# Two batches share 512-column matmuls in a two-layer transformer kernel

**Profiler page.** The page is one execution under the profiler, slowest core; times in us unless marked ns, Lnnn a source line. Parts: engine busy times, 40 slices in busy tenths (PEclk is TensorE's granted clock), DMA queues, the critical chain, the costliest instruction groups (busy, mean ns, idle before and its releaser), DMA issues.

```text
span 251.8 us, 6727 instructions
## 1 busy us (share of the span) xinstructions
PE 239.2 (95%) x2398; PEld 216.6 (86%) x2398; DVE 197.1 (78%) x591; ACT 159.8 (63%) x290; POOL 169.5 (67%) x226
## 2 busy tenths in 40 slices
PE   8898999999999999999999999989989999999991
PEld 8797898878789889999999997676678998999980
DVE  2459995968967576997989999999998619866674
ACT  4583169297788979637654367847797963655451
POOL 8584031837876762979929349887877975965663
PEclk9999999999999999999999999999999999999997
DMA  5967767773132342244555024464001000010003
GB/s 152 261 172 201 182 183 210 214 178 127 51 122 84 97 156 88 83 129 146 166 172 144 3 64 118 141 187 132 4 4 45 0 4 0 3 42 1 3 0 125
DMA packets 23312, 26.39 MB, mean 105 GB/s; under 512 B 3184, under 2 KB 18288, under 8 KB 23280
## 3 DMA queue, kind: packets, MB, share of 16 engines
q1 hardware_dynamic: 23136, 25.71, 35.8%
q10 hardware_dynamic: 144, 0.26, 0.4%
HBM read 12.20 MB, written 1.05 MB: 53 GB/s over the span
## 4 chain that ended last, share of the span: by engine, by line
PE 73%; DVE 7%; DMA 7%; ACT 4%; issue 4%; SPq 2%; POOL 2%; POOLq 0%; ACTq 0%; DVEq 0%
PE psum L566 10%; PE psum L567 9%; PE psum L568 9%; PE psum L741 6%; PE psum L742 6%; PE psum L686 5%; PE psum L661 5%; DMA x<-x_nat 3%; PE psum L775 3%; PE psum L776 2%; PE psum L629 2%; PE psum L689 2%; PE psum L664 2%; PE psum L633 2%; DMA k_stack<-k_part 2%
## 5 line engine op out<-in xcount | busy, mean ns | idle before, releaser
L857 ACT ACTIVATE probs<-psum 128x768 f32<-128x768 f32 x64 | 48.8, 808 | 12.4 <-PE psum L664 10.3
L1264 POOL TENSOR_TENSOR hidden<-hf,hidden 128x512 fp32r<-128x512 f32 x24 | 31.3, 1310 | 16.1 <-ACT hidden L899 16.0
L1224 POOL TENSOR_SCALAR_AFFINE_SELECT probs<-probs 128x512 f32<-128x512 f32 x48 | 30.9, 654 | 11.0 <-ACT probs L857 10.3
L1009 DVE TENSOR_REDUCE block_max<-psum 128x6 f32<-128x768 f32 x32 | 28.6, 944 | 2.6 <-PE psum L633 2.5
L661 PE MATMUL psum<-q_stack,k_stack 98*128 98x256 bf16 x128 | 28.3, 275 | 1.8 <-ACT probs L857 1.4
L1109 DVE SCALAR_TENSOR_TENSOR hf<-th,psum 128x512 f32<-128x512 f32 x28 | 19.1, 681 | 12.1 <-ACT th L888 4.3
L1020 DVE CUSTOM_DVE_ANT_0 masked<-psum,mask 128x256 bf16<-128x256 f32 x64 | 26.5, 415 | 1.3 <-issue 0.7
L566 PE MATMUL psum<-xT_hi,gu_hi 128*128 128x256 f32 x88 | 25.5, 289 | 0.0
L567 PE MATMUL psum<-xT_lo,gu_hi 128*128 128x256 f32 x88 | 24.9, 283 | 0.0
L568 PE MATMUL psum<-xT_hi,gu_lo 128*128 128x256 f32 x88 | 24.9, 283 | 0.0
L664 PE MATMUL psum<-q_stack,k_stack 98*128 98x128 bf16 x128 | 24.6, 218 | 0.0
(11 more groups left out here) (168 smaller groups left out, 897.6 us busy)
## 6 DMA issues: line engine op xcount, KB each, us to landing
q_stack<-q_part SPq DMA_DIRECT2D x48, 128.0 KB, 2.8
k_stack<-k_part SPq DMA_DIRECT2D x48, 128.0 KB, 2.5
raw<-f SPq DMA_DIRECT2D x24, 256.0 KB, 2.8
raw<-a SPq DMA_DIRECT2D x8, 256.0 KB, 4.1
raw<-f0gu SPq DMA_DIRECT2D x4, 352.0 KB, 4.5
x<-x_nat SPq DMA_DIRECT2D x4, 256.0 KB, 6.6
raw<-f0dn SPq DMA_DIRECT2D x3, 256.0 KB, 3.8
out<-x SPq DMA_DIRECT2D x3, 256.0 KB, 2.3
```

The lines of the kernel that those rows point to most:

```text
L857: nc.scalar.activation(probs[(n - 1) % 4][:, :, :], place(key)[:, :, 0:T + P], ACT.Exp, scale=SC).then_inc(exp_done, 1)
L1009: nc.vector.tensor_reduce(block_max[b % 2][:, 2 * i:2 * i + 2, 1:4], both(key)[:, :, 0:3 * P].rearrange("p j (c t) -> p j c t", t=P), mybi ...
L1224: pool.affine_select(out=diag, in_=diag, compare_op=ALU.is_ge, fill=0.0, base=0, pattern=[[0, 2], [0, 2], [1, P]], channel_multiplier=-1). ...
L1264: pool.tensor_tensor(hidden[(n - 1) % NHID][1][:, :, :], hf[n % 2][:, :].rearrange("p (a t) -> p a t", a=2), hidden[(n - 1) % NHID][0][:, ...
```

**Starting point.**

- time, median of 3: 253.19 us
- profiled execution, span: 251.8 us
- TensorE matmuls busy: 239.2 us (95%), 2398 matmuls
- TensorE weight loads busy: 216.6 us (86%)
- VectorE busy: 197.1 us (78%)
- ScalarE busy: 159.8 us (63%)
- GpSimd busy: 169.5 us (67%)
- chain that ended last: TensorE 73%, VectorE 7%, DMA 7%

**Reference program.**

```
x = _layernorm(x + _L0_attn_ref(x, L0_attn_w_project, L0_attn_w_out), axis=-1)
x = _layernorm(x + _L0_ffn_ref(x, L0_ffn_gate_w, L0_ffn_up_w, L0_ffn_down_w, ...), axis=-1)
x = _layernorm(x + _L1_attn_ref(x, L1_attn_Wq, L1_attn_bq, ...), axis=-1)
x = _layernorm(x + _L1_ffn_ref(x, L1_ffn_W_up, L1_ffn_W_gate, L1_ffn_W_down), axis=-1)

# layer 0's FFN (704 inner features); layer 1's has 1024 and weights rounded to three values
g = jnp.einsum('th,ih->ti', xf, gate_w) * gate_s
u = jnp.einsum('th,ih->ti', xf, up_w) * up_s
hdn = jax.nn.silu(g) * u
out = jnp.einsum('ti,hi->th', hdn, down_w) * down_s
```

**Modification.** Pairs of batches are named for two kinds of step. In a pair, one step serves batches 2 and 3: the moving operand is 512 tokens wide. A paired QK step makes one tile of 128 rows of q or k for both batches (four steps 020 to 023 in place of four); a paired GU step makes one tile of inner features, with half of its columns from each batch (layer 0: parts 0 to 5, layer 1: parts 0 to 7). Layer 0's last part holds the 64 inner features left over, gate and up in one tile. The D steps stay apart for each batch, with one tile of inner features each, and read their half of the hidden tile. All five tables of orders and the table of PSUM banks are new. Batches 0 and 1, and layer 1's q and k, keep 256 columns.

```diff
+QK_PAIRS = ((0, 2),)
+GU_PAIRS = ((0, 2), (1, 2))
...
 TENSOR_STEPS = """
...
-    ST:130-1 GU:102-3 ST:132-3 XT:210 D:100-1 ST:134-5 PV:130-1 GU:110 ST:136-7 D:102 O:120 PV:132-3 GU:111-3 XT:220
-    D:103 D:110-1 O:130 D:112-3 GU:120-2 XT:230 GU:123 GU:130-1 D:120-2 GU:132-3 D:123 D:130-3
...
+    XT:210 O:120 D:102 PV:132-3 GU:110 D:103 GU:111 O:130 GU:112 D:110 GU:113 XT:220 XT:230 D:111-2 GU:120-2 D:113
+    GU:123-4 D:120 D:130 GU:125 D:121 D:131 GU:126 D:122 D:132 GU:127 D:123 D:133 D:124 D:134 D:125 D:135 D:126
+    D:136 D:127 D:137
 """
...
 VECTOR_STEPS = """
...
-    UT:121 O:110 TERN:1011 IV:121 GU:102-3 YB:120 XT:210 O:120 UT:130-1 IV:130-1 GU:110-1 YB:130 GU:112-3 XT:220
-    D:100 O:130 D:110 GU:120-1 XT:230 GU:122-3 GU:130-3 D:120 DT:130-1 NT:130-1
...
+    TERN:1010 YB:120 GU:102 TERN:1011 UT:130 GU:103 IV:130 XT:210 O:120 UT:131 IV:131 YB:130 GU:110 D:100 O:130
+    GU:111-2 XT:220 XT:230 GU:113 GU:120-7 D:110 D:120 DT:130-1 NT:130-1
 """
...
+    def group_of(pairs, l, b):
+
+        for first in (b - 1, b):
+            if (l, first) in pairs:
+                return (first, first + 1)
+        return (b,)
+
+    def wide(pairs, l, b):
+        return len(group_of(pairs, l, b)) == 2
...
                 if step == "QK":
...
+                    tok = slice(b * T, (b + len(group)) * T)
+                    for n, j in enumerate(halves):
+                        c = slice(which * D + j * P, which * D + (j + 1) * P)
                         for kt in range(KT):
-                            last = three(o[:, j * T:(j + 1) * T], wa_hi[:, kt, c], wa_lo[:, kt, c],
-                                         xT_hi[:, kt, xcols(b)], xT_lo[:, kt, xcols(b)], kt == 0, kt == KT - 1)
+                            last = three(o[:, n * T:(n + len(group)) * T], wa_hi[:, kt, c], wa_lo[:, kt, c],
+                                         xT_hi[:, kt, tok], xT_lo[:, kt, tok], kt == 0, kt == KT - 1)
...
                 if step == "GU":
+                    group = group_of(GU_PAIRS, l, b)
                     if i == 0:
-                        pe.wait_ge(xT_done, NB + nth("XT", 2 * l, b))
+                        for b_ in group:
+                            pe.wait_ge(xT_done, NB + nth("XT", 2 * l, b_))
...
+                    n = 3 - len(group)
+                    tok = slice(b * T, (b + len(group)) * T)
                     for part in range(2):
-                        for a in range(2):
-                            mt = 2 * i + a
+                        for a in range(n):
+                            mt = n * i + a
                             if l == 0 and mt == FULL0 and part:
-
                                 continue
-                            o = o2[:, part, a * T:(a + 1) * T]
+                            o = (o2 if only_rest(l, b, i) else o2[:, part, :])[:, a * T:(a + len(group)) * T]
                             for kt in range(KT):
-                                x_hi, x_lo = xT_hi[:, kt, xcols(b)], xT_lo[:, kt, xcols(b)]
+                                x_hi, x_lo = xT_hi[:, kt, tok], xT_lo[:, kt, tok]
...
                 if step == "D":
...
+                    group = group_of(GU_PAIRS, l, b)
+                    made = (l, group[0], i)
+                    n = nth("HI", *made)
...
+                    tiles = [(b - group[0], i)] if len(group) == 2 else [(0, 2 * i), (1, 2 * i + 1)]
                     for tt in range(TT):
                         tok = slice(tt * P, (tt + 1) * P)
                         oo = o[:, tt, :]
-                        for a in range(2):
-
-                            kt = 2 * i + a
+                        for a, kt in tiles:
+
...
                 if step == "D":
-                    dve.wait_ge(d_mm, nth("D", l, b, (MT0, MT1)[l] // 2 - 1))
+                    dve.wait_ge(d_mm, nth("D", *last_d(l, b)))
```

More of the change, by code:

```diff
@@ L103 @@
[L103 to L107, removed]
@@ new lines @@
+    S:032 ST:024 V:030 S:033 PV:020-1 S:034-6 XT:000 S:037 ST:025 O:010 ST:026-7 MX:030 GU:000-1 ST:030-1 PV:022-3
+    XT:010 GU:002 ST:032-3 GU:010 PV:030-1 ST:034-5 D:000 ST:036-7 D:001 O:020 D:002 GU:011 PV:032-3 GU:012 D:010
+    TS:100 XT:020 XT:100 O:030 D:011 QK:100-1 D:012 XT:030 TS:101 V:100 GU:020-1 XT:110 GU:022 QK:110 S:100-1
+    QK:111 GU:023 S:102 D:020 GU:024 S:103-4 GU:025 D:030 D:021 D:031 S:105-6 D:022 S:107 D:032 D:023 D:033 D:024
+    D:034 D:025 S:110 MX:100 V:110 S:111 D:035 XT:120 TS:102 ST:100 S:112-3 ST:101 QK:120 XT:130 ST:102 S:114
@@ new lines @@
+    MX:030 IV:020 O:010 GU:000-1 YM:020 UT:021 IV:021 XT:010 YM:021 YB:020 GU:002 UT:030 GU:010 IV:030 HL:002 O:020
+    YM:030 D:000 UT:031 IV:031 YM:031 YB:030 GU:011-2 XT:020 XT:100 O:030 TS:100 HL:012 QK:100 TERN:100 XT:030
+    D:010 TERN:101 QK:101 GU:020 TS:101 XT:110 TERN:102 GU:021-2 TERN:103 QK:110 S:100 QK:111 S:101-2 TERN:104
+    GU:023 TERN:105 S:103 GU:024 S:104-5 GU:025 S:106 HL:025 S:107 D:020 MX:100 S:110 D:030 S:111 XT:120 S:112-3
+    TERN:106 QK:120 XT:130 S:114 QK:121 S:115 QK:130 S:116-7 TERN:107 UT:100 MX:110 QK:131 TS:102 S:120 IV:100
@@ new lines @@
+    LN:110 TERN:102 SPLIT:101 HI:020 TERN:103 HI:021 TERN:104 SPLIT:110 TERN:105 HI:022 TERN:106 HI:023 SPLIT:111
+    HI:024 LN:120 LN:130 ST:100-1 TERN:107 SPLIT:120 ST:102 SPLIT:121 ST:103-4 PREP1:003 SPLIT:130 ST:105-7
+    TERN:108 YM:100 ST:110-1 SPLIT:131 ST:112-3 YM:101 TERN:109 ST:114 YT:100 ST:115 XC:100 ST:116-7 LN:200
+    ST:120-3 XC:110 ST:124 XC:120 ST:125-6 YM:110-1 ST:127 TERN:1010 YT:110 HI:100 ST:130 YM:120 ST:131 TERN:1011
+    YM:121 ST:132-3 LN:210 HI:101 YT:120 ST:134-5 HI:102 YM:130 ST:136-7 HI:103 XC:130 YM:131 LN:220 YT:130 HI:110
@@ L149 @@
+    LN:300 LN:230 HI:111-3 HI:120-7 LN:310 LN:320 LT:130-1
 """
 SYNC_STEPS = """
[L151 to L154, removed]
@@ L157 @@
+    RAW:0028 MID:110-1 LO:111 ML:100 MX:100 RAW:0029 TOP:120 MID:120 RAW:0030 LO:120 TOP:121 LO:121 MID:121 MX:110
+    ML:110 RAW:0031 TOP:130 MID:130 RAW:0032 LO:130 TOP:131 LO:131 MID:131 MX:120 ML:120 RAW:0033 MX:130 ML:130
+    RAW:0034 LN:300 LN:310 LN:320 LT:130-1
 """
 BANKS = """
[7 rows of a table removed]
[7 rows of a table added]
 """
@@ L187, in program @@
     for kind in {q[0] for w in walked for q in w}:
+        if kind == "D":
+            count.update({q: n + 1 for n, q in enumerate(q for q in order if q[0] == kind)})
+            continue
         runs = [[q for q in w if q[0] == kind] for w in walked]
@@ L211, in nb_of, with qk_of, qk_part, gu_steps @@
         return NB * l + b
+    def group_of(pairs, l, b):
[5 more added lines that the diff above has]
+        return len(group_of(pairs, l, b)) == 2
+    def qk_of(l, b, i):
+        g = group_of(QK_PAIRS, l, b)
+        return (l, b, i) if len(g) == 1 else (l, g[0], 2 * i + 1)
+    def qk_part(l, b, i):
+        return (i // 2, (i % 2,)) if wide(QK_PAIRS, l, b) else (i, (0, 1))
+    def gu_steps(l, b):
+        return (MT0, MT1)[l] // (1 if wide(GU_PAIRS, l, b) else 2)
+    def last_gu(l, b):
+        return (l, group_of(GU_PAIRS, l, b)[0], gu_steps(l, b) - 1)
+    def shared_rest(l, b, i):
+        return l == 0 and i == gu_steps(l, b) - 1
+    def only_rest(l, b, i):
+        return wide(GU_PAIRS, l, b) and shared_rest(l, b, i)
+    def hl_count(l, b, i):
+        return len([q for q in pool_order if q[0] == "HI" and q[1:] <= (l, b, i)])
+    def last_d(l, b):
+        return (l, b, gu_steps(l, b) - 1)
+    def d_of(step):
+        _, l, b, i = step
+        return [(l, b_, i) for b_ in group_of(GU_PAIRS, l, b)]
+    first_d = [next(q for q in order if q[0] == "D" and q[1] == l) for l in range(2)]
+    hidden_steps = [q for q in act_order if q[0] == "HI"]
+    assert hidden_steps == sorted(hidden_steps) and order[-1] == ("D",) + last_d(1, NB - 1)
     def users(l, b):
@@ L261, in program @@
         ds_b = sb("ds_b", [P, D])
-        part_of = [[[sb(f"{name}_part{n}_{m}", [P, 2 * T], bf16) for n in range(3)] for name in "qk"] for m in range(2)]
+        parts_all = [[sb(f"{name}_part{n}", [P, 2, 2 * T], bf16) for n in range(3)] for name in "qk"]
         left = [sb(f"{name}_left", [P, 2 * T]) for name in "qk"]
@@ L407, in both, with part_of, part_made, as_made @@
             return psum[:, lo:hi + 1:hi - lo, :]
+        def part_of(l, b, i, part):
+            return parts_all[i][part][:, nb_of(l, b) % 2, :]
+        def part_made(l, b, i, part):
+            if wide(QK_PAIRS, l, b):
+                return parts_all[i // 2][part][:, :, (i % 2) * T:(i % 2 + 1) * T]
+            return part_of(l, b, i, part)
+        def as_made(l, b, a):
+            return a.rearrange("p (m t) -> p m t", m=2) if wide(QK_PAIRS, l, b) else a
+        def stacked_before(l, b, i, part):
+            for b_ in group_of(QK_PAIRS, l, b):
+                for q in batches[max(0, nb_of(l, b_) - 2):max(0, nb_of(l, b_) - 1)]:
+                    yield (q_stacked, k_stacked)[qk_part(l, b, i)[0]][nb_of(*q) % SLOTS][part], stacked_by(*q, part)
+        def gate_of(step):
```

(100 more changed lines are left out.)

109 lines of the change are left out of this document (53 added, 56 removed), and 14 rows, old and new, of the table BANKS.

**Forecast.** The prediction took TensorE to bound the kernel where the change acts: 253.2 - 2.4 (wide matmuls) + 1.6 (tail) + 0.5 (new waits) = 252.9 us, put a little lower at 252.6 us, 8 in 10 between 249.8 and 255.6.

**Outcome.** The edit cost 4.0% of the run time.

The changed kernel takes 262.63 us (median of 4 runs, 262.37 to 262.70) against 252.70 us for the kernel before on the same chip (251.83 to 253.33): a ratio of 1.0398, with a 95% interval of 1.0368 to 1.0428. It is 9.9 us slower. The profiled executions differ by about as much: spans of 260.8 and 251.8 us.

A forecast was written before the change was run, and what follows sets the result against it.

The forecast's parts named there:

- TensorE bounds the kernel where the wide matmuls are: Layer 1's FFN: TensorE is busy for all of 15.00 us in two stretches, with 128 matmuls in each at full clock.
- Wide matmuls save 2.4 us: Layer 0's q, k, gate, up and layer 1's gate, up: 154 joined pairs remove 2.2 to 2.5 us from TensorE's path.
- The tail costs 1.6 us: Kernel's end: VectorE's some 2.1 us for batch 2 are covered only by four last matmuls (0.5 us), adding 1.6 us.
- New waits on TensorE cost 0.5 us: Start of paired gate and up: both batches need batch 3's normalized x first, adding 0.5 us of net TensorE waits.
- The strongest way to the other side: Paired stages, both layers: waits on batch 3's chain from its output projection, 1.5 us each instead of 0.5 in all; 255.5 us.
- A hope of the prediction: Attention stages: new orders could take some short waits, so the likeliest time was put a little below 252.9, at 252.6 us.

**Why the prediction was wrong.**

The prediction was 252.6 us, in a range of 249.8 to 255.6; the kernel takes 262.63 us.

The main cause of the slowdown is new waiting of TensorE: in the profiled execution its matmuls start 8.6 us later in all than their work explains, 5.5 us of it in layer 1's attention, and at most 1.7 us of the 8.6 are a stretch at half clock instead of a wait. Batches 2 and 3 now move through the kernel nearly in step, in orders made for that, and cover less of each other's chains; how much of the waiting comes from the pairing and how much from these particular orders is not shown. Behind the last matmul another 1.9 us are lost, and the work of TensorE is 1.5 us less; together that is the 9.0 us between the two profiled spans.

Two runs bear on this. With the changed kernel's own orders, but every 512-column matmul issued as two of 256, the kernel took 264.31 us, against 253.76 for the kernel before, as slow as the changed one: the width isn't what costs. And with the orders of the kernel before left alone up to the end of layer 1's attention, and only layer 1's gate and up paired behind it, it took 258.93 us against 253.58. This pair, in that order, costs 5.4 us: 2.4 are one wait ahead of batch 3's output projection, 1.4 a stretch at half clock right behind that wait, 1.9 the tail of the profile. So a pair alone can bring such waits. But the wait of 2.4 us is not in the changed kernel, whose added waiting lies mainly in layer 1's attention, where this run has none; that part no run parts from the new orders.

Point by point:

- TensorE bounds the kernel where the wide matmuls are. That holds: it is busy for 14.95 and 14.99 of 15.00 us in two stretches of layer 1's FFN.
- Wide matmuls save 2.4 us (14 to 16 ns for each of 154 pairs). The mechanism was right, the size was not. The rate had been taken from bf16 score matmuls, which take 0.44 ns a column. The float32 ones of 512 columns start 229 ns apart, not 220, and those of 256 columns 119 ns, not 117: 9 ns a pair, 1.4 us in all. The Trainium skill, page "TensorE: Matmul & The Clock Gate", section "Back-to-back issue gap", gives N / 2.4 + 2.5 ns for an isolated matmul of N columns at full clock. By that, as an estimate, 512 columns would take 215.8 and 256 columns 109.2 ns, and a pair would save 2.5 ns; the traces show longer distances and 9 ns, and the measurement decides.
- The tail costs 1.6 us, as VectorE walks batch 2's residual sum and statistics before batch 3's. This came as described: batch 3's residual sum starts at 254.64 us, behind batch 2's, although the last matmul started at 253.1. From the last matmul's start to the end it is 7.7 us instead of 5.8: 1.9 us.
- New waits on TensorE cost 0.5 us, where paired gate and up need batch 3's normalized x. This is the step that failed: 8.6 us were measured, with the slow stretch in it. It looked at one place, the start of layer 1's paired stage, and there the changed kernel has 0.7 us more, about as said. Left out were the stages ahead of it, where the new orders were put at nothing or at a small gain: 5.5 us more in layer 1's attention and 2.4 us more before layer 1's first scores. What the trace shows there: VectorE is busy for 71.82 of 75 us in layer 1's attention of the kernel before, so it can hardly catch up; in the changed kernel it does 30.21 us of work instead of 35.02 between 75 and 120 us, and by 195 us it is 7.1 us of work behind. TensorE's waits on VectorE went from none of 0.2 us or more to 4.6 us, and VectorE's share in the chain that ended last from 7% to 14%, though its own busy time hardly changed (197.1 to 198.7 us). One reading is that layer 0's pairs hold batch 2 back: its last down matmul of layer 0 starts at 143.2 us instead of 132.1, and batch 3's at 146.1 instead of 143.1. That is not shown to be the cause, for a kernel without any pair, with all orders set anew, has nearly the same lateness of VectorE (31.70 and 69.26 us of work in the same two stretches, against 30.21 and 69.01) and took 262.69 us.
- The strongest way to the other side was said to be 1.5 us of such waits in each layer, 255.5 us in all (its own terms give 255.4). That it would be waits was right. The place was not, as most of them lie in layer 1's attention and not in the paired stages, and the size was 3.0 us against 8.6.

A hope of the prediction, that new orders might take some of the attention's short waits, went the other way. Two kernels without any pair, in which the orders of all engines had been set anew, took 9.1 and 5.0 us more than the kernel before; in the profiled execution of the second a single transfer came 3.0 us late for TensorE. So new orders alone can cost nearly as much as the whole change did (9.9 us).

What stays open: how the 9.9 us divide between the pairs and the particular orders. Between kernels whose orders had all been set anew, all pairs cost 3.5 us in one set and 11.4 us in another, and in the latter layer 0's pairs alone cost more than all together (14.5 us), so these sizes hold much of the orders' own quality. Layer 0's pairs were not tried in the untouched orders of before. Nor is it shown that no other order around layer 1's pair would wait less.

**What to carry to other kernels.**

Before joining the work of two batches, list what each batch covered for the other: a stage that waits for the later of two batches takes the earlier one's work away from the time of the later one's chain, and the chain (here 4.3 and 5.5 us, each over three engines) can then lie open. Weigh that against what the join saves, measured for the very operation and type: here 9 ns a pair, 0.6 us for layer 1's 64 pairs, against 5.4 us that the kernel lost when only these were joined. In a schedule tuned to the microsecond, a control with new orders and nothing else may cost nearly as much as the change itself (here 9.1 against 9.9 us), so leave the orders untouched up to the place of the change if its price is to be read.

**What the runs showed of the hardware.**

The granted clock can fall after TensorE had waited, and the slow stretch can cost over half as much again as the wait. In the kernel with only layer 1's pair, a wait of 2.40 us ended at 215.56 us; from about 216.9 to 220.3 us the engine ran at half clock (0.50, that is 1.2 of 2.4 GHz), with float32 matmuls of 256 columns 0.21 us apart instead of 0.12, though it was busy throughout; that cost 1.4 us. In a kernel without pairs a stretch at half clock (0.50 from 40 to 42 us) followed a wait of 3.0 us. The changed kernel shows such a stretch from about 166.4 to 169.9 us, after TensorE had been busy for 1.29 of the 2 us from 164 to 166; at half rate 3.4 us cost at most 1.7 us. The kernel before shows no such stretch ahead of its end. The Trainium skill, page "TensorE: Matmul & The Clock Gate", section "What's actually happening", says that the clock follows how busy the engine has been; these traces agree, with the levels of 1.00 and 0.50.
